# A 1-core transformer block: the first norms on GpSimd, a buffer for each sorted batch, no idle products at the end, new orders

**Trace summary.** How to read it: one execution, slowest core, us unless ns; L and a number is a source line. 1 busy time by engine, 2 the same in 40 slices (tenths; PEclk the granted TensorE clock), 3 DMA queues, 4 the chain that set the end, 5 groups by cost and what they waited for, 6 DMA issues and landing times.

```text
span 634.5 us, 13558 instructions
## 1 busy us (share of the span) xinstructions
PE 613.2 (97%) x4804; PEld 573.7 (90%) x4804; DVE 490.0 (77%) x1202; ACT 374.5 (59%) x734; POOL 233.6 (37%) x233
## 2 busy tenths in 40 slices
PE   6799899999999999999999999999999999999998
PEld 4689889999999989999999999989999989889895
DVE  4895799397978787977888888889699983674573
ACT  3896477357745675558645784567367654673332
POOL 6963540045234332424162334250423400314661
...
GB/s 265 105 137 1 17 20 1 3 18 39 2 35 18 23 18 35 18 2 39 2 51 2 26 23 26 40 17 1 36 6 35 92 97 130 150 139 103 109 137 97
DMA packets 30593, 33.55 MB, mean 53 GB/s; under 512 B 5208, under 2 KB 26880, under 8 KB 30528
## 3 DMA queue, kind: packets, MB, share of 16 engines
...
## 4 chain that ended last, share of the span: by engine, by line
PE 84%; DVE 9%; POOL 3%; issue 2%; DMA 1%; ACT 1%; DVEq 0%; ACTq 0%; POOLq 0%; SPq 0%
PE bank_C L788 3%; PE bank_F L788 3%; PE bank_G L788 2%; PE bank_Y L811 2%; PE bank_Y L812 2%; PE bank_Y L813 2%; PE bank_A L788 2%; PE bank_E L788 2%; DVE mx L1467 2%; PE bank_D L919 2%; PE bank_B L788 2%; PE bank_G L919 2%; PE bank_D L788 2%; PE bank_G L703 1%; DVE t L1458 1%
## 5 line engine op out<-in xcount | busy, mean ns | idle before, releaser
L1290 POOL TENSOR_TENSOR rot_c<-rot_c,rot_s 128x512 f32<-128x512 f32 x40 | 51.7, 1296 | 93.2 <-DVE rot_s L1450 92.6
L1340 POOL TENSOR_TENSOR ri<-ss,half_neg 128x8 f32<-128x8 f32 x16 | 26.2, 1646 | 31.6 <-DVE ss L1531 31.1
L811 PE MATMUL bank_Y<-w_hi,att_hi 128*128 128x256 f32 x128 | 37.4, 292 | 0.0
L812 PE MATMUL bank_Y<-w_lo,att_hi 128*128 128x256 f32 x128 | 36.2, 283 | 0.0
L813 PE MATMUL bank_Y<-w_hi,att_lo 128*128 128x256 f32 x128 | 36.1, 282 | 0.0
L1360 POOL DMA_INDIRECT prob<-ys,row_at x24 | 23.1, 962 | 27.2 <-DMA ys<-rot_s 17.6
L1357 POOL DMA_INDIRECT xs<-arena,row_at x12 | 11.9, 993 | 44.9 <-DVE row_at L1686 42.1
L788 PE MATMUL bank_C<-val,prob 128*128 128x65 f32 x208 | 25.0, 273 | 0.0
L788 PEld LDWEIGHTS bank_C<-val,prob 128*128 128x128 f32 x208 | 24.3, 192 | 0.3 <-ACT prob L1126 0.3
L811 PEld LDWEIGHTS bank_Y<-w_hi,att_hi 128*128 128x128 f32 x128 | 24.2, 189 | 0.1
L812 PEld LDWEIGHTS bank_Y<-w_lo,att_hi 128*128 128x128 f32 x128 | 24.2, 189 | 0.1
...
## 6 DMA issues: line engine op xcount, KB each, us to landing
...
```

Of the source, the lines that this page charges most:

```text
L811: mm(o, l_hi, r_hi, start=(g == 0 and it == 0 and p == 0), stop=False, skip_group_check=True)
L812: mm(o, l_hi, r_lo, start=False, stop=False, skip_group_check=True)
L1290: tt(rot[n % 2], rot[n % 2], rot_s[n % 2][:].rearrange("p t h d -> p (t h) d"), ALU.add).then_inc(done["a_rot"], 1)
L1340: tt(ri[n][:], ss[n][:], half_neg[:], ALU.pow).then_inc(done["b_ri"], 1)
```

**Starting point.**

- time, median of 3 (lowest to highest): 637.83 us (637.21 to 638.17)
- the profiled execution's own time: 636.33 us
- its span: 634.5 us
- busy: PE, DVE, ACT, POOL: 613.2 (97%), 490.0 (77%), 374.5 (59%), 233.6 (37%) us
- granted TensorE clock: 1.00 of full speed in every stretch read
- idle products (L731): 44, 379 ns each at the median; 14 at the start, 30 at the end
- the first norm's `a_norm` on DVE (L1427): 16 instructions 128x256, 406 ns each at the median
- POOL's bias addition (L1294), 128x512: 8, 1423 ns each on average

**Task.**

```python
x = _layernorm(x + attn(x, Wq, Wkv, Wo, bo))                       # stage a
x = _layernorm(x + xattn(ctx_768, x, mask, ...))                   # stage b
logits = xf @ gate_w.T; w, sel = top_k(logits, 2); w = softmax(w)  # stage c
expert_out = einsum('nc,edc->ned', xf, expert_w)
x = _layernorm(x + einsum('ne,ned->nd', w_full, expert_out))
```

**Change tried.**

- `a_norm` moves from DVE to POOL and writes `xr` instead of `x1`, so it waits for `b_x2` of the batch before; `b_bias` then adds in place. The buffer `x1` goes.
- Each of the six sorted batches has its own buffer for gathered results (`yg`) and for the residual (`kept`), in places that the attention's tiles occupied; `s_y` writes `result`, two buffers in turn.
- The 30 idle products at the end are gone; the 14 at the start all stand ahead of the first projection.
- The constants `gains` are loaded from SP's queue instead of ACT's; `fills` is split in two steps that stand next to each other.
- All five lists of ORDER are new.

```diff
-        0.idle:0 0.idle:1 0.idle:2 0.idle:3 0.idle:4 0.idle:5 0.a_proj:K/A 0.idle:6 0.idle:7 0.idle:8 0.idle:9
-        0.idle:10 0.idle:11 0.idle:12 0.idle:13 0.a_proj:V/B 0.b_ct/C 0.a_proj:0/D 0.a_turn:K/E 0.a_proj:1/F
...
-        7.b_pv:0/D 6.c_expert:3/C 7.b_scores:1:0/F 7.b_scores:1:1/B 7.b_scores:1:2/A 0.s_sum/E 7.b_pv:1/G 1.s_sum/D
-        7.b_ot/C 6.c_expert:4/F 6.c_expert:5/B 7.b_wo/A 6.c_expert:6/G 7.idle:0 7.idle:1 6.c_expert:7/E 7.idle:2
-        7.idle:3 7.idle:4 7.idle:5 7.idle:6 7.c_x2t/C 2.s_sum/F 7.c_gate/B 7.idle:7 7.c_expert:0/A 3.s_sum/D
-        7.c_expert:1/G 7.c_expert:2/E 7.c_expert:3/C 7.c_expert:4/B 7.c_expert:5/A 7.c_expert:6/F 4.s_sum/G 7.idle:8
-        7.idle:9 7.c_expert:7/E 7.idle:10 5.s_sum/C 7.idle:11 7.idle:12 7.idle:13 7.idle:14 7.idle:15 7.idle:16
-        7.idle:17 7.idle:18 7.idle:19 7.idle:20 7.idle:21 7.idle:22 7.idle:23 7.idle:24 7.idle:25 7.idle:26 7.idle:27
-        7.idle:28 7.idle:29
+        0.idle:0 0.idle:1 0.idle:2 0.idle:3 0.idle:4 0.idle:5 0.idle:6 0.idle:7 0.idle:8 0.idle:9 0.idle:10 0.idle:11
+        0.idle:12 0.idle:13 0.a_proj:K/A 0.b_ct/B 0.a_turn:K/C 0.a_proj:V/D 0.a_proj:0/E 0.a_proj:1/F 0.a_proj:2/G
...
+        0.s_turn:14/D 7.b_max:0/E 0.s_mm:13/C 7.b_max:1/A 0.s_turn:15/B 0.s_mm:14/F 7.b_max:2/E 7.b_max:3/D
+        0.s_mm:15/G 6.c_gate/C 7.b_mrow/A 6.c_expert:0/B 6.c_expert:1/F 7.b_scores:0:0/E 7.b_scores:0:1/D
+        7.b_scores:0:2/G 6.c_expert:2/A 6.c_expert:3/C 6.c_expert:4/E 7.b_pv:0/D 6.c_expert:5/B 7.b_scores:1:0/G
+        7.b_scores:1:1/F 7.b_scores:1:2/A 0.s_sum/C 7.b_pv:1/E 6.c_expert:6/D 7.b_ot/B 1.s_sum/G 7.b_wo/F
+        6.c_expert:7/A 2.s_sum/E 3.s_sum/D 7.c_x2t/B 4.s_sum/C 7.c_gate/F 7.c_expert:0/A 5.s_sum/G 7.c_expert:1/B
+        7.c_expert:2/E 7.c_expert:3/F 7.c_expert:4/D 7.c_expert:5/A 7.c_expert:6/B 7.c_expert:7/C
...
         yb = [t[:].rearrange("p t h d -> p (t h d)") for t in rot_s]
-        yg = [t[:].rearrange("p j n -> p (j n)") for t in prob]
-        kept = [x_t, x_n]
+
+        yg = [t[:].rearrange("p h n -> p (h n)").bitcast(F32) for t in (*t1, *t2)]
+        yg += [t[:].rearrange("p j n -> p (j n)") for t in prob]
+        kept = [t[1][:, 2 * i:2 * i + 2, :].bitcast(F32) for t in (k1, k2) for i in range(2)] + [x_t[:], x_n[:]]
+        result = [t[:].rearrange("p t h d -> p t (h d)") for t in (att, rot_s[0])]
...
             def s_back(b):
-                if b < 2:
-                    last = [("a_xlo", B - 1), ("a_norm", B - 1)][b]
-                    sp.wait_ge(done[last[0]], nth(*last))
-                    if b:
-                        sp.wait_ge(done["b_z"], nth("b_z", B - 1))
+                if b < 4:
+                    sp.wait_ge(done["a_scores"], nth("a_scores", B - 1, HKV - 1, 1, NT - 1))
+                elif b == 4:
+                    sp.wait_ge(done["a_xlo"], nth("a_xlo", B - 1))
                 else:
-                    landed_ge(sp, "s_out", b - 2)
+                    sp.wait_ge(done["a_norm"], nth("a_norm", B - 1))
+                    sp.wait_ge(done["b_z"], nth("b_z", B - 1))
                 landed_ge(sp, "c_keep", b)
                 sp.nop(nofuse=True)
-                sp.dma_start(kept[b % 2][:], x2_kept[b].rearrange("(t p) c -> p t c", p=P)).then_inc(landed["s_back"][b % 2], 16)
+                sp.dma_start(kept[b], x2_kept[b].rearrange("(t p) c -> p t c", p=P)).then_inc(back_in[b], 16)
 
             def s_out(b):
                 sp.wait_ge(done["s_y"], nth("s_y", b))
                 sp.nop(nofuse=True)
-                sp.dma_start(out[b].rearrange("(t p) c -> p t c", p=P), kept[b % 2][:]).then_inc(landed["s_out"][b % 2], 16)
+                sp.dma_start(out[b].rearrange("(t p) c -> p t c", p=P), result[b % 2]).then_inc(landed["s_out"][b % 2], 16)
...
             def s_sum(b):
 
-                landed_ge(pe, "s_back", b)
-                landed_ge(pe, "s_took", b)
+                pe.wait_ge(back_in[b], 16)
+                pe.wait_ge(took_in[b], 2 * NT * 16)
                 pe.wait_ge(done["s_diag"], nth("s_diag", b))
                 o = take(("s_sum", b))
                 for it in range(NT):
                     dst = o[:, it * D:(it + 1) * D]
                     for n in range(2):
                         at = (n * NT + it) * D
-                        mm(dst, diagonal(b, n * NT + it), yg[b % 2][:, at:at + D], start=(n == 0), stop=False)
+                        mm(dst, diagonal(b, n * NT + it), yg[b][:, at:at + D], start=(n == 0), stop=False)
                     ins_ = mm(dst, ident[:], kept_of(b)[it], start=False, stop=True)
...
             def s_y(b):
                 act.wait_ge(done["s_rs"], nth("s_rs", b))
-                last_norm(f"s{b % 2}", kept_of(b), sums_of(b)).then_inc(done["s_y"], 1)
+                if b >= 2:
+                    landed_ge(act, "s_out", b - 2)
+                elif b == 0:
+                    act.wait_ge(done["a_ot"], nth("a_ot", B - 1, HKV - 1))
+                last_norm(f"s{b % 2}", result_of(b), sums_of(b)).then_inc(done["s_y"], 1)
...
-            def b_bias(b):
-                pool.wait_ge(done["a_norm"], nth("a_norm", b))
+            def a_norm(b):
+                pool.wait_ge(done["a_rs"], nth("a_rs", b))
                 if b:
                     pool.wait_ge(done["b_x2"], nth("b_x2", b - 1))
                 else:
                     pool.wait_ge(done["s_tri"], 1)
-                biased(xr, x1, xbo).then_inc(done["b_bias"], 1)
+                for t in range(NT):
+                    ins_ = nc.gpsimd.tensor_scalar(xr[:, t, :], x_n[:, t, :], mv["a"][:, t, 0:1], rs["a"][:, t:t + 1],
+                                                   ALU.subtract, ALU.mult)
+                ins_.then_inc(done["a_norm"], 1)
+
+            def b_bias(b):
+                pool.wait_ge(done["a_norm"], nth("a_norm", b))
+                biased(xr, xr, xbo).then_inc(done["b_bias"], 1)
...
-                if b < 2:
-                    pool.wait_ge(done["a_pv"], nth("a_pv", B - 1, HKV - 1, b))
-                if b >= 2:
-                    pool.wait_ge(done["s_sum"], nth("s_sum", b - 2))
+                if b >= 4:
+                    pool.wait_ge(done["a_pv"], nth("a_pv", B - 1, HKV - 1, b - 4))
+                else:
+                    pool.wait_ge(done["a_scores"], nth("a_scores", B - 1, HKV - 1, 1, NT - 1))
                 pool.nop(nofuse=True)
                 for n in range(2 * NT):
-                    gather(yg[b % 2][:, n * D:(n + 1) * D], ys, result_at[:, b, n:n + 1]).then_inc(landed["s_took"][b % 2], 16)
+                    gather(yg[b][:, n * D:(n + 1) * D], ys, result_at[:, b, n:n + 1]).then_inc(took_in[b], 16)
...
-            def a_norm(b):
-                dve.wait_ge(done["a_rs"], nth("a_rs", b))
-                if b:
-                    dve.wait_ge(done["b_bias"], nth("b_bias", b - 1))
-                normed("a", tiles_of(x1), tiles_of(x_n), P, NT).then_inc(done["a_norm"], 1)
```

More of the change, by code:

```diff
@@ L78 @@
[L78 to L82, removed]
@@ new lines @@
+        0.a_turn:0/A 0.a_proj:3/D 0.a_max:0:0/C 0.a_turn:1/B 0.a_max:0:1/E 0.a_max:0:2/F 0.a_max:0:3/G 0.a_mrow:0/A
+        0.a_max:1:0/C 0.a_max:1:1/E 0.a_max:1:2/F 1.a_proj:K/G 0.a_max:1:3/D 0.a_scores:0:0:0/A 0.a_scores:0:0:1/B
+        0.a_scores:0:1:0/C 0.a_scores:0:1:1/E 0.a_mrow:1/F 0.a_pv:0:0/A 0.a_turn:2/D 0.a_pv:0:1/B 0.b_cproj/C
+        0.a_ot:0/E 0.a_scores:1:0:0/F 0.a_scores:1:0:1/A 0.a_scores:1:1:0/G 0.a_max:2:0/B 0.a_max:2:1/D
+        0.a_scores:1:1:1/F 0.a_max:2:2/E 0.a_turn:3/A 0.a_max:2:3/B 0.a_wo:0 0.a_mrow:2/D 0.a_pv:1:0/G 0.a_max:3:0/E
@@ new lines @@
+        0.a_max:3:1/B 0.a_max:3:2/D 0.a_pv:1:1/F 0.a_max:3:3/A 0.a_scores:2:0:0/E 0.a_scores:2:0:1/G
+        0.a_scores:2:1:0/B 0.a_scores:2:1:1/D 0.a_ot:1/F 0.a_mrow:3/E 1.a_turn:K/A 0.a_pv:2:0/G 0.a_pv:2:1/B 0.a_wo:1
+        0.a_scores:3:0:0/D 0.a_scores:3:0:1/E 0.a_scores:3:1:0/F 0.a_ot:2/C 0.a_scores:3:1:1/G 0.b_cturn/B
+        0.a_pv:3:0/A 0.a_pv:3:1/D 0.a_wo:2 1.a_proj:V/E 0.a_ot:3/F 1.a_proj:0/G 1.a_proj:1/C 0.a_wo:3 1.a_proj:2/A
+        1.a_proj:3/B 1.a_turn:0/D 1.a_turn:1/E 0.b_zt/F 1.a_max:0:0/G 1.a_max:0:1/C 1.a_max:0:2/A 1.a_max:0:3/B
@@ new lines @@
+        2.a_proj:K/D 1.a_mrow:0/G 1.a_max:1:0/C 1.a_max:1:1/A 0.b_proj:q/F 0.b_proj:k/B 1.a_max:1:2/G
+        1.a_scores:0:0:0/E 1.a_scores:0:0:1/C 1.a_scores:0:1:0/A 1.a_scores:0:1:1/G 1.a_max:1:3/E 1.a_turn:2/C
+        1.a_pv:0:0/A 1.a_mrow:1/F 0.b_turn:q/G 1.a_pv:0:1/E 1.a_max:2:0/D 1.a_max:2:1/A 0.b_proj:v/F 1.a_ot:0/B
+        1.a_max:2:2/C 0.b_turn:k/E 0.b_maxc:0/D 0.b_maxc:1/A 1.a_scores:1:0:0/F 1.a_scores:1:0:1/G 1.a_scores:1:1:0/C
+        1.a_scores:1:1:1/B 1.a_wo:0 1.a_turn:3/D 1.a_max:2:3/F 1.a_pv:1:0/G 1.a_mrow:2/A 1.a_pv:1:1/C 1.a_max:3:0/B
@@ new lines @@
+        2.a_max:0:0/C 2.a_max:0:1/B 2.a_max:0:2/A 0.b_pv:0/E 2.a_max:0:3/G 3.a_proj:K/D 0.b_scores:1:0/C
+        0.b_scores:1:1/B 0.b_scores:1:2/A 2.a_max:1:0/F 2.a_max:1:1/E 2.a_mrow:0/G 2.a_max:1:2/C 2.a_max:1:3/B
```

(106 more changed lines are left out.)

360 lines of the change are left out of this document (130 added, 230 removed).

**Effect.** Run time went up by 2.0%.

| | before | after |
|---|---|---|
| time, median (lowest to highest) | 637.52 us (635.62 to 638.17), 4 runs | 648.50 us (647.76 to 649.83), 4 runs |
| ratio, 95% interval | | 1.0196 (1.0173 to 1.022) |
| span of the profiled execution | 634.5 us | 645.9 us |
| that execution's own time | 636.33 us | 647.76 us |
| mean granted clock | 1.00 | 0.978 |

A forecast was written before the change was run, and what follows sets the result against it. PE was taken to bound the kernel from 40 to 560 us, a store-load chain its end. Gains of 3.1 us (end), 1.2 us (start) and 2 us (middle) summed to 6.3 us: 631.5 us forecast, between 627.5 and 635.5.

The forecast's parts named there:

- The start: Start of the kernel: 2.65 us of idle products between two projections go; counted as 1.2 us gained, as DVE's chain takes over.
- The middle: Between start and end: DVE loses 16 norms (6.5 us), nearly all off the path; with new orders, 2 us gained.
- the 8.3 us of waiting: PE's waiting between 40 and 560 us, where it works 511.71 of 520 us; all that could be won there.
- The norm on GpSimd: Norms moved to POOL, 37% busy: said to bear what it gains, at perhaps 1.4 us a batch, as its bias addition.
- the named danger: At eight batch borders: POOL's norms delay short roots PE waits on, losing what the end gives: 640 us; slower 0.05.
- The end: After batch 7's last output projection: 25.1 us of PE work, then final accumulation last, 6.2 us to span's end; 3.1 us gained.
- The range: Whole kernel: between 627.5 and 635.5 us, with chances faster 0.88, same 0.07, slower 0.05.

**Why the prediction was wrong.**

**The main cause** of the 11.0 us is the new order of the first 45 us. With the first part of all five lists, transfers included, in the old order and the rest of the change in place, the kernel took 641.05 us instead of 648.50: 7.4 us, or 6.2 us if each is set against the kernel before on its own chip. In the traces the two are 6.6 us apart at the end. Two things are in it. The transfer list puts the context and its masks ahead of the second load of weights, whose split on ScalarE starts at 9.4 instead of 6.6 us; with the old compute lists but the new transfers the kernel took 644.32 us, so that is about 3.3 us (2.4 us against the kernel before on each run's own chip). The compute lists are about 4 us: PE's turn of the first keys stands ahead of the second projection and waits 3.3 us for GpSimd's rotation, and DVE's weight splits stand among the maxima, for which PE waits 2.2 us. How the 4 us divide between these two was read from the trace and not tried.

**The start, predicted as a gain of 1.2 us, is the step that failed.** The prediction saw that 2.65 us of products of ones between two projections go, and read them as work that goes. They stood where PE had to wait anyway: the split that the second projection needs ends at 13.4 us, and so do they. That split in DVE's timeline before:

```profile
12.73 0.68 DVE L1412 TENSOR_TENSOR w_lo<-arena,w_hi 128x512 fp32r<-128x512 f32 x1
```

What took their place was a real wait, 3.3 us at 10 us, and the clock fell behind it. The prediction also took DVE's chain as given, where the list of that very chain is changed: maxima and weight splits swap. The size is off by 9.4 us (8.2 us behind instead of 1.2 us ahead).

**The middle, predicted as a gain of 2 us, lost 5.8 us** (11.4 + 2.6 - 8.2). The prediction bounded the gain by the 8.3 us of waiting of the kernel before, and put no bound on the other side. Two waits carry most of it in the trace: 2.0 us for z, up to 84 us, and 1.6 us for maxima, up to 306 us, each with 3.4 us at half clock behind it. Two short waits near 522 us (0.6 and 0.9 us) add little, as the kernel before waits 0.9 us there too. The wait for maxima comes of the moved norm: batch 3's norm, 2.44 us on GpSimd, stands on its chain ahead of a short root. With the norm back on VectorE in the new lists that wait and its half clock were gone, worth 3.4 us, but the kernel took 648.67 us all the same, since GpSimd's bias then waited for VectorE's norm and PE 4.0 us for what stood behind that. Which swap of the lists makes the wait for z was not tried.

**The clock was not in the sum at all.** The trace of before showed 1.00 in every stretch read, and the prediction took that as a property of the kernel. It is one of its waits: the longest of before after the first useful product was 1.4 us, and the five falls came after waits of 1.6 to 3.3 us. Length alone does not decide, as a wait of 4.1 us ahead of that first product left the clock of before at 1.00. Filling the waits with products of ones took away the five falls and brought 4.7 us (643.84 us); the rest of the loss stayed.

**The norm on GpSimd was mis-sized, and its danger half seen.** Priced at 1.4 us a batch, like GpSimd's bias addition, it takes 2.45 us (two of 1.22 us; DVE 0.41 us each). The prediction named the delay of the short roots as the way to a slower kernel, at 640 us. With the norm's move alone, in the old compute lists and with the new order of the transfers, the kernel took 677.71 us; 4.8 us of that came of the transfers, about 36 us of the norm with the bias and the load it holds up. The new lists put the first of a batch's short roots ahead of its bias. That avoids most of this, but not all: behind 90 us the kernel with the norm back on VectorE was 4.7 us quicker, after it had lost 3.4 us by a wait of its own. So the named danger is real, it has a part in the middle's loss, and it is not the main cause.

**The end held.** Predicted were 25.1 us of PE work from batch 7's last output projection, the accumulation as the last work, 6.2 us from there, and 3.1 us gained. Measured: 25.7 us (613.1 to 638.8), the accumulation last, 6.2 us, and 2.6 us gained (32.8 instead of 35.4 us from batch 7's second residual addition). The same stretch took 32.8 to 32.9 us in the profiles of three other kernels with the new end, and 34.9 us in one with the old end and the norms on GpSimd. So the gain of 2 to 2.6 us does not hang on the rest of the lists.

**The range** ended at 635.5 us and the chance of slower was 0.05. Both rested on counting lists made anew as a small gain. No row of the kernel before says what a new list does.
